# First attention: products for the row maxima in 64 rows, two at a time on the halves of TensorE's rows

## The chip, the cores and the metric

The kernel runs on one core of one Trainium2 chip. A core has five engines that work at the same time and meet through semaphores: TensorE (matmuls, results into PSUM), VectorE, ScalarE, GpSimd and SyncE, which issues transfers. The metric is the device time of one execution in microseconds, and lower is better. In the profile PE is TensorE (PEld its loads of weights), DVE is VectorE, ACT is ScalarE and POOL is GpSimd.

## The reference, cut to what matters

Two layers, each an attention and a mixture of experts. The change lies in the first attention, on 2048 tokens with 16 heads of 64:

```python
q = rope((c_q @ w_up_q.T).reshape(b, s, 16, 64).transpose(0, 2, 1, 3))
k = rope((c_kv @ w_up_k.T).reshape(b, s, 16, 64).transpose(0, 2, 1, 3))
scores = einsum('bhqd,bhkd->bhqk', q, k) / sqrt(64)
attn = softmax(scores, axis=-1)
out = einsum('bhqk,bhkd->bhqd', attn, v)
```

Softmax subtracts some number per query before the exponential. The result does not depend on which number it is, as long as it is close to the row's maximum.

## The kernel before

**Tiles.** Each of the 16 heads takes its queries in 4 chunks of 512 (a *group* g is one head and one chunk, 64 groups), and each group takes its 2048 keys in 16 tiles of 128. A *step* is two key tiles of a group: 8 steps a group (KPAIR), 32 a head (STEPS), 512 in all. Queries and keys are held as float16 pairs, a high and a low half. `q_a` has the high half of q twice, in rows 0 to 63 and again in 64 to 127. `k_a` has the low half of k in rows 0 to 63 and the high half in rows 64 to 127. `k_b` and `q_b` have 65 rows: the high half of k and the low half of q, and in row 64 ones and the shift of each query.

**A step on TensorE** has four parts. Parts 0 and 1 are `score(st, 0)` and `score(st, 1)`: two matmuls each (L600 and L601) of 128 keys by 512 queries. Parts 2 and 3 are `weigh` for the step four earlier (LAG): 12 matmuls each of 64 or 65 columns (L617, L619, L621). ScalarE turns each score tile into exponentials twice (L429, L430), GpSimd subtracts the two for the low half (L380), and `weigh` waits for that.

**The other work** of TensorE is a list of *units* that fill a bank of PSUM, made by `aux_units` and sorted by a time in steps. The units of a step are dealt out to the ends of its four parts. VectorE empties the banks (`empty`) in the same order. There are three banks (AUX = 3) in a ring: unit u uses bank u mod 3, and `aux_free` counts emptied units. Kinds of unit:

- *rope*, two for each chunk of q or k, two matmuls each (L550, L551). VectorE multiplies the first by cosine (L472), the second in place by sine (L475), and adds (L480); ScalarE then makes the high half, GpSimd the low one (L374). They fall at steps 8m+3 (k) and 8m+7 (q).
- *max*, 16 for each group: 128 queries by 512 keys (L568). VectorE reduces each to its row maxima (L494), and after the 16th makes the negated maximum of each query (L510). They run over the steps 8g-12 to 8g-5, before their group begins.
- *shift*, at step 8m+4: four products of one column that turn those maxima into a row (L573); VectorE copies it into row 64 of `q_b` (L497).
- *v*, twice a head; *turn* (L578, step 8m+5) and *out* (L585, step 8m+7), for the four groups of every second head (the odd ones).

VectorE also divides by the sums at step 8m+4 (L518, L520). Before layer 1's turn the kernel has no other matmul of 64 rows or fewer. In layer 1 there are the index scores, with 128 rows at L1644 and 64 rows at L1645, and the scores of far keys (L1607), on alternating 64-row halves and strips of 32 columns.

Of the kernel before, what the change touches and what calls it, by code (L numbers as in the profile page):

```python
# [17 lines left out]
P = 128  # L18
# [3 lines left out]
CH = 512  # L22
NCH = T // CH
# [5 lines left out]
LAT0 = 64  # L29
# [248 lines left out]
KPAIR = KT0 // 2  # L278
STEPS = NCH * KPAIR
ALL = H0 * STEPS  # L280
QT = CH // P
# [5 lines left out]
AUX = 3  # L287
ROPED = 4
QRING = 4
# [12 lines left out]
def aux_units():  # L302

    plan = []
    for h in range(H0):
        for c in range(NCH):
            g, end = NCH * h + c, KPAIR * (NCH * h + c + 1) + LAG
            for kind in "kq":
                plan += [(rope_at(kind, h, c), "rope", (kind, h, c, part)) for part in range(2)]
            plan += [(KPAIR * g - 12.5 + n / 2, "max", (g, n)) for n in range(NCH * QT)]  # L310
            plan += [(KPAIR * g - 3.5, "shift", g), (end, "norm", g)]
            plan += [(end + 1.5, "turn", g), (end + 3, "out", g)] if h % 2 else []
        plan += [(STEPS * h - 15 + 2 * i, "v", (h, i)) for i in range(2)]
    return sorted(plan, key=lambda w: w[0])
# [11 lines left out]
def heads(nc, dram, x, keep):  # L326
    with ExitStack() as ctx:
# [3 lines left out]
        ka = [sb(f"k_a{i}", [P, T], F16) for i in range(2)]  # L331
# [34 lines left out]
        with nc.Block() as block:  # L366
# [167 lines left out]

            @block.tensor
            def _(pe):
                def fill(kind, arg):

                    u = unit_no[kind, arg]
                    bank = aux[u % AUX][:]  # L540
                    if u >= AUX:
                        pe.wait_ge(aux_free, u - AUX + 1)
                    if kind == "rope":
                        of, h, c, part = arg
                        w = keep[("wq", "wq_sw", "wk", "wk_sw")[2 * (of == "k") + part]][:, h * P:(h + 1) * P]
                        hi, lo = (keep["cq1"], keep["cq2"]) if of == "q" else (keep["ck1"], keep["ck2"])
                        cols = slice(c * CH, (c + 1) * CH)
                        if h == 2 and c == 0:
                            pe.wait_ge(weight_ready, len(WEIGHTS))
                        pe.matmul(bank, w, hi[:, cols], start=True, stop=False)  # L550
                        ins = pe.matmul(bank, w, lo[:, cols], start=False, stop=True)  # L551
                    elif kind == "v":
                        h, half = arg
                        if h == 2 and half == 0:
                            pe.wait_ge(weight_ready, len(WEIGHTS))
                        for t in range(8):
                            tok = (8 * half + t) * P
                            w, out = keep["wv"][:, h * DH0:(h + 1) * DH0], bank[:, t * DH0:(t + 1) * DH0]
                            pe.matmul(out, keep["ck1"][:, tok:tok + P], w, start=True, stop=False)
                            ins = pe.matmul(out, keep["ck2"][:, tok:tok + P], w, start=False, stop=True)  # L560
                    elif kind == "max":
                        g, n = arg
                        h, t, c = g // NCH, n % QT, n // QT
                        if n == 0:
                            pe.wait_ge(hi_ready, rope_no["q", h, g % NCH] + 1)
                        if t == 0:
                            pe.wait_ge(lo_ready, rope_no["k", h, c] + 1)
                        ins = pe.matmul(bank, qa[g % QRING][:, t * P:(t + 1) * P], ka[h % 2][:, c * CH:(c + 1) * CH],  # L568
                                        start=True, stop=True)
                    elif kind == "shift":  # L570
                        pe.wait_ge(shift_ready, arg + 1)
                        for t in range(QT):
                            ins = pe.matmul(bank[LAT0:LAT0 + 1, t * P:(t + 1) * P], shift[arg % 2][:, t:t + 1], ident16[:],  # L573
                                            start=True, stop=True)
                    elif kind == "turn":
                        pe.wait_ge(norm_ready, arg + 1)
                        for i in range(QT):
                            ins = pe.transpose(bank[:, i * P:(i + 1) * P],  # L578
                                               heads_out[:, QT * (arg % NCH) + i, :, :].rearrange("p a d -> p (a d)"),
                                               ident[:])  # L580
                    elif kind == "out":
                        pair = arg // NCH // 2
                        pe.wait_ge(aux_free, unit_no["turn", arg] + 1)
                        for i in range(QT):
                            ins = pe.matmul(bank[:, i * P:(i + 1) * P], headsT[:, i * P:(i + 1) * P],  # L585
                                            keep["w_out"][:, pair * D:(pair + 1) * D], start=True, stop=True)
                    ins.then_inc(aux_full, 1)

                def score(n, i):

                    g, h, tile = n // KPAIR, n // STEPS, 2 * n + i
                    if n % KPAIR == 0 and i == 0:
                        pe.wait_ge(lo_ready, rope_no["q", h, g % NCH] + 1)
                        pe.wait_ge(aux_free, unit_no["shift", g] + 1)
                    if tile >= SCORES:
                        pe.wait_ge(probs_ready, tile - SCORES + 1)
                    key = 2 * (n % KPAIR) + i
                    keys = slice(key * P, (key + 1) * P)
                    out = scores[tile % SCORES][:]
                    pe.matmul(out, ka[h % 2][:, keys], qa[g % QRING][:], start=True, stop=False)  # L600
                    pe.matmul(out, kb[h % 2][:, keys], qb[g % QRING][:], start=False, stop=True  # L601
                              ).then_inc(scores_ready, 1)

                def weigh(n, i):

                    g, h, kt = n // KPAIR, n // STEPS, 2 * (n % KPAIR) + i
                    if n % STEPS == 0 and i == 0:
                        pe.wait_ge(aux_free, unit_no["v", (h, 1)] + 1)
                    if kt == 0 and g >= 2:
                        pe.wait_ge(norm_ready, g - 1)  # L610
                    if i == 0:
                        pe.wait_ge(low_ready, n + 1)
                    high, low = v[h % 2][:, kt, 0:DH0 + 1], v[h % 2][:, kt, DH0 + 1:]
                    for t in range(QT):
                        queries = slice(t * P, (t + 1) * P)
                        out = acc[g % 2][:, t * (DH0 + 1):(t + 1) * (DH0 + 1)]
                        pe.matmul(out, probs_hi[:, n % SLOTS, i, queries], high, start=(kt == 0 and t == 0), stop=False,  # L617
                                  skip_group_check=True)
                        pe.matmul(out[:, 0:DH0], probs_hi[:, n % SLOTS, i, queries], low, start=False, stop=False,  # L619
                                  skip_group_check=True)  # L620
                        ins = pe.matmul(out, probs_lo[:, n % SLOTS, i, queries], high, start=False,  # L621
                                        stop=(kt == KT0 - 1), skip_group_check=True)
                    if i:
                        ins.then_inc(probs_used, 1)

                pe.wait_ge(keep["head_w_in"], 2 * 16)
                for kind, arg in in_step([w for w in units if w[1] != "norm"], -1):
                    fill(kind, arg)
                for st in range(ALL):
                    now = in_step([w for w in units if w[1] != "norm"], st)  # L630
                    for part in range(4):
                        if part < 2:
                            score(st, part)
                        elif st >= LAG:
                            weigh(st - LAG, part - 2)
                        for kind, arg in now[part * len(now) // 4:(part + 1) * len(now) // 4]:
                            fill(kind, arg)
                for n in range(ALL - LAG, ALL):
                    for i in range(2):
                        weigh(n, i)  # L640
                for kind, arg in in_step([w for w in units if w[1] != "norm"], ALL):
                    fill(kind, arg)
# [1325 lines left out]
```

## Time and profile before

| what | value |
|---|---|
| median of 3 runs | 2362.13 us (2362.0 to 2366.04) |
| the profiled execution, its own time | 2360.19 us |
| its span, first to last instruction | 2358.3 us |
| mean granted TensorE clock | 0.916 |
| TensorE matmuls busy | 2112.4 us (90%) |
| GpSimd busy | 1843.2 us (78%) |
| VectorE busy | 1792.3 us (76%) |
| ScalarE busy | 1715.6 us (73%) |

Shares are means over stages with different limits. Matmul rows are pipelined: a 512-column row is shown with 0.38 us although the next may start 0.22 us after it, so starts tell more than durations. A granted clock of 1.00 is 2.4 GHz and 0.50 is 1.2 GHz.

### The profile page before, as it was taken

How to read it: one execution, taken by the hardware profiler on the slowest of the kernel's cores; microseconds unless marked ns; L12 is line 12 of the kernel's file. 1: busy time of each engine (PE TensorE's matmuls, PEld its weight loads, DVE VectorE, ACT ScalarE, POOL GpSimd, SP SyncE). 2: the span in 40 equal slices, each digit the busy share in tenths (PEclk: the TensorE clock that was granted, in tenths of full speed). 3: DMA queues.
4: the chain of work that ended last, by engine and by line, in shares of the span. 5: the costliest groups of instructions: out<-in, count | busy, mean ns of one | idle time of the engine just before them, and what ended most of it. 6: DMA issues, size and time to landing. Idle time of an engine off the chain costs nothing. (4 is left out here: it accounts for less than half of the span.)

```text
span 2358.3 us, 56801 instructions
## 1 busy us (share of the span) xinstructions
PE 2112.4 (90%) x22652; PEld 1268.7 (54%) x22652; DVE 1792.3 (76%) x3458; ACT 1715.6 (73%) x3498; POOL 1843.2 (78%) x1255
## 2 busy tenths in 40 slices
PE   5899999999999999999999599764989889888768
PEld 1466666666666666666666366521445444444434
DVE  7788888888888888888886579689877666766224
ACT  4898998988988889889899456452676656565443
POOL 4899999999999999999999456207777777777710
PEclk8999999999999999999999789885899888887779
DMA  4000000000000000000000000111111111111100
GB/s 147 1 2 2 2 2 2 2 2 2 2 2 2 2 2 2 2 2 2 2 2 2 15 18 24 43 29 32 45 35 31 36 31 35 30 31 36 31 24 24
DMA packets 40769, 43.72 MB, mean 19 GB/s; under 512 B 16625, under 2 KB 28737, under 8 KB 40257
## 3 DMA queue, kind: packets, MB, share of 16 engines
q0 software_dynamic: 16384, 16.81, 3.6%
q1 hardware_dynamic: 24128, 23.35, 3.4%
q8 instruction: 178, 2.92, 0.5%
q14 instruction: 79, 0.64, 0.1%
HBM read 34.35 MB, written 1.57 MB: 15 GB/s over the span
## 5 line engine op out<-in xcount | busy, mean ns | idle before, releaser
L380 POOL TENSOR_TENSOR probs_lo<-probs,probs_hi 128x1024 f16<-128x1024 f32 x512 | 1076.1, 2126 | 42.6 <-ACT probs L430 42.1
L494 DVE TENSOR_REDUCE part_max<-aux 128x1 f32<-128x512 f32 x1024 | 677.5, 686 | 91.2 <-PE aux L568 86.8
L429 ACT ACTIVATE probs_hi<-scores 128x512 f16<-128x512 f32 x1024 | 628.2, 613 | 134.1 <-PE scores L601 116.8
L1396 POOL DMA_INDIRECT far<-key_table,placeT x512 | 509.0, 994 | 245.7 <-issue 155.7
L430 ACT ACTIVATE probs<-scores 128x512 f32<-128x512 f32 x1024 | 633.7, 619 | 0.0
L617 PE MATMUL acc<-v,probs_hi 128*128 128x65 f16 x4096 | 451.3, 193 | 2.3 <-POOL probs_lo L380 2.3
L619 PE MATMUL acc<-v,probs_hi 128*128 128x64 f16 x4096 | 452.5, 195 | 0.0
L621 PE MATMUL acc<-v,probs_lo 128*128 128x65 f16 x4096 | 450.8, 192 | 0.0
L617 PEld LDWEIGHTS acc<-v,probs_hi 128*128 128x128 f16 x4096 | 382.6, 96 | 82.6 <-POOL probs_lo L380 2.5
L619 PEld LDWEIGHTS acc<-v,probs_hi 128*128 128x128 f16 x4096 | 380.1, 97 | 75.5
L568 PE MATMUL aux<-k_a,q_a 128*128 128x512 f16 x1024 | 392.3, 383 | 5.0 <-DVE roped L480 2.4
L600 PE MATMUL scores<-q_a,k_a 128*128 128x512 f16 x1024 | 388.9, 380 | 6.6 <-ACT probs L430 6.5
L601 PE MATMUL scores<-q_b,k_b 65*128 65x512 f16 x1024 | 390.0, 381 | 0.0
L621 PEld LDWEIGHTS acc<-v,probs_lo 128*128 128x128 f16 x4096 | 381.7, 99 | 0.0
L601 PEld LDWEIGHTS scores<-q_b,k_b 65*128 65x128 f16 x1024 | 100.1, 98 | 112.6 <-issue 0.5
L568 PEld LDWEIGHTS aux<-k_a,q_a 128*128 128x128 f16 x1024 | 100.1, 98 | 83.0 <-DVE part_max L494 13.8
L1035 DVE TENSOR_TENSOR far_turned<-far,cos_far 128x512 f32<-128x512 f32 x32 | 22.2, 695 | 160.7 <-DMA far<-key_table,placeT 160.6
L600 PEld LDWEIGHTS scores<-q_a,k_a 128*128 128x128 f16 x1024 | 100.4, 98 | 81.6 <-ACT probs L430 26.1
L1415 ACT ACTIVATE farT<-a_turn 128x512 f32<-128x512 f32 x64 | 38.1, 596 | 130.4 <-PE a_turn L1577 130.2
L846 POOL TENSOR_TENSOR e_hid_lo<-e_hid,e_hid_hi 128x512 f16<-128x512 f32 x64 | 74.2, 1160 | 63.4 <-ACT e_hid_hi L802 63.4
L1577 PE MATMUL a_turn<-ident,far 128*128 128x128 f32 x256 | 52.3, 338 | 66.2 <-DVE far L1041 65.0
L472 DVE TENSOR_TENSOR rope_term<-aux,cos 128x512 f32<-128x512 f32 x128 | 88.5, 691 | 26.2 <-PE aux L551 23.2
(296 smaller groups left out, 4051.2 us busy)
## 6 DMA issues: line engine op xcount, KB each, us to landing
far<-key_table,placeT POOLq DMA_INDIRECT x512, 2.4
qT<-qT SPq DMA_DIRECT2D x16, 256.0 KB
e_w<-in_e_w SPq DMA_DIRECT2D x48, 64.0 KB, 1.9
x<-in_x SPq DMA_DIRECT2D x4, 256.0 KB, 4.0
cos<-in_cos SPq DMA_DIRECT2D x1, 1024.0 KB, 6.5
sin<-in_sin SPq DMA_DIRECT2D x1, 1024.0 KB, 8.6
e_w<-in_e_w SPq DMA_DIRECT2D x2, 512.0 KB, 4.2
out<-x SPq DMA_DIRECT2D x4, 256.0 KB, 2.7
```

Source lines behind the costliest of these rows:

```text
L380: pool.tensor_tensor(probs_lo[:, slot], probs[:, wide], probs_hi[:, slot], ALU.subtract).then_inc(low_ready, 1)
L429: act.activation(probs_hi[:, slot, i], bank, ACT.Exp, scale=float(DH0) ** -0.5)
L430: act.activation(probs[:, wide, i], bank, ACT.Exp, scale=float(DH0) ** -0.5).then_inc(probs_ready, 1)
L472: dve.tensor_tensor(term[r % 2][:], bank, keep["cos"][:, cols], ALU.mult).then_inc(aux_free, 1)
L494: dve.tensor_reduce(part_max[g % 2][:, n % QT, n // QT:n // QT + 1], bank, AX.X, ALU.max).then_inc(aux_free, 1)
L568: ins = pe.matmul(bank, qa[g % QRING][:, t * P:(t + 1) * P], ka[h % 2][:, c * CH:(c + 1) * CH], start=True, stop=True)
L600: pe.matmul(out, ka[h % 2][:, keys], qa[g % QRING][:], start=True, stop=False)
L601: pe.matmul(out, kb[h % 2][:, keys], qb[g % QRING][:], start=False, stop=True).then_inc(scores_ready, 1)
L617: pe.matmul(out, probs_hi[:, n % SLOTS, i, queries], high, start=(kt == 0 and t == 0), stop=False, skip_group_check=True)
L619: pe.matmul(out[:, 0:DH0], probs_hi[:, n % SLOTS, i, queries], low, start=False, stop=False, skip_group_check=True)
L621: ins = pe.matmul(out, probs_lo[:, n % SLOTS, i, queries], high, start=False, stop=(kt == KT0 - 1), skip_group_check=True)
L1396: pool.indirect_dma_start(far[m][:, i, :], None, keep["table"], bass.IndirectOffsetOnAxis(ap=placeT[t % PLACES][:, i:i + 1], axis=0)).then ...
```

## The change

Four edits. In the plan, the times of the 16 maxima of a group go in pairs: n // 2 in place of n / 2, so the odd ones move half a step earlier. On TensorE a pair of max units is issued at the place of the first: two matmuls of 64 rows, the first on rows 0 to 63 (high k from `k_b`), the second on rows 64 to 127 (high k from `k_a`), into two successive banks; it waits until both banks are free. The maxima are thus of high times high, without the low half of k; the shift that they give changes a little, the softmax does not. Of a rope of k the maxima wait for ScalarE's high half (`hi_ready`) and no longer for GpSimd's low half. That wait moves to `score`, in the first group of each head.

```diff
-            plan += [(KPAIR * g - 12.5 + n / 2, "max", (g, n)) for n in range(NCH * QT)]
+            plan += [(KPAIR * g - 12.5 + n // 2, "max", (g, n)) for n in range(NCH * QT)]
...
+                def fill_maxima(u, g, n):
+
+                    h, t, c = g // NCH, n % QT, n // QT
+                    if u + 1 >= AUX:
+                        pe.wait_ge(aux_free, u + 1 - AUX + 1)
+                    if n == 0:
+                        pe.wait_ge(hi_ready, rope_no["q", h, g % NCH] + 1)
+                    if t == 0:
+                        pe.wait_ge(hi_ready, rope_no["k", h, c] + 1)
+                    for half, keys in enumerate((kb[h % 2], ka[h % 2])):
+                        rows, queries = slice(LAT0 * half, LAT0 * half + LAT0), slice((t + half) * P, (t + half + 1) * P)
+                        pe.matmul(aux[(u + half) % AUX][:], qa[g % QRING][rows, queries],
+                                  keys[rows, c * CH:(c + 1) * CH], start=True, stop=True).then_inc(aux_full, 1)
+
                 def fill(kind, arg):
 
                     u = unit_no[kind, arg]
                     bank = aux[u % AUX][:]
+                    if kind == "max":
+                        if arg[1] % 2 == 0:
+                            fill_maxima(u, *arg)
+                        return
                     if u >= AUX:
                         pe.wait_ge(aux_free, u - AUX + 1)
...
-                    elif kind == "max":
-                        g, n = arg
-                        h, t, c = g // NCH, n % QT, n // QT
-                        if n == 0:
-                            pe.wait_ge(hi_ready, rope_no["q", h, g % NCH] + 1)
-                        if t == 0:
-                            pe.wait_ge(lo_ready, rope_no["k", h, c] + 1)
-                        ins = pe.matmul(bank, qa[g % QRING][:, t * P:(t + 1) * P], ka[h % 2][:, c * CH:(c + 1) * CH],
-                                        start=True, stop=True)
...
+                    if g % NCH == 0 and key % QT == 0:
+                        pe.wait_ge(lo_ready, rope_no["k", h, key // QT] + 1)
```

## Rows read from the trace of the kernel before

**Rows 1.** Busy time of each engine in a stretch, granted clock, DMA.
```profile
600.00:800.00 200.00, 198.61 (x2714) 126.86 (x2713) 172.45 (x284) 181.36 (x363) 195.09 (x104) 1.00 0.01 2
```

**Rows 2.** Timeline of PE in one step: start us, us, what.
```profile
606.82 0.38 PE L600 MATMUL scores<-q_a,k_a 128*128 128x512 f16 x1
...
607.26 0.38 PE L568 MATMUL aux<-k_a,q_a 128*128 128x512 f16 x1
607.47 0.19 PE L617 MATMUL acc<-v,probs_hi 128*128 128x65 f16 x1
...
607.81 0.19 PE L621 MATMUL acc<-v,probs_lo 128*128 128x65 f16 x1
607.93 0.38 PE L573 MATMUL aux<-ident,shift 128*1 128x128 f16 x4
608.25 0.20 PE L617 MATMUL acc<-v,probs_hi 128*128 128x65 f16 x1
```

**Rows 3.** Timeline of PE: a q rope, an output product, the same rope later.
```profile
771.12 0.38 PE L550 MATMUL aux<-cq,wq 128*128 128x512 f16 x1
771.34 0.38 PE L551 MATMUL aux<-cq,wq 128*128 128x512 f16 x1
...
849.44 1.05 PE L585 MATMUL aux<-w_out,headsT 128*128 128x128 f32 x8
850.33 0.38 PE L600 MATMUL scores<-q_a,k_a 128*128 128x512 f16 x1
...
928.07 0.38 PE L550 MATMUL aux<-cq,wq 128*128 128x512 f16 x1
```

**Rows 4.** Timeline of POOL, from 604 us.
```profile
604.72 1.16 POOL L374 TENSOR_TENSOR q_b<-roped,q_a 64x512 f16<-64x512 f32 x1
605.85 8.39 POOL L380 TENSOR_TENSOR probs_lo<-probs,probs_hi 128x1024 f16<-128x1024 f32 x4
```

**Rows 5.** Timeline of PE in layer 1: index scores and far scores.
```profile
1721.92 0.39 PE L1644 MATMUL a_idx<-ki_hi,qi 128*128 128x512 f16 x1
1722.25 0.39 PE L1645 MATMUL a_idx<-ki_lo,qi 64*128 64x512 f16 x1
1722.57 0.34 PE L1599 MATMUL a_score<-mask,unit 128*128 128x384 bf16 x1
...
1723.46 0.42 PE L1607 MATMUL a_score<-farT,qT 64*32 64x128 f32 x8
...
1724.74 0.38 PE L1644 MATMUL a_idx<-ki_hi,qi 128*128 128x512 f16 x1
1725.05 0.39 PE L1645 MATMUL a_idx<-ki_lo,qi 64*128 64x512 f16 x1
```

**Rows 6.** One line's instructions, 1690 to 1692 us: durations in ns, min/median/max.
```profile
L1607 PE MATMUL a_score<-farT,qT x8: 269/281/294, 1690.9 to 1691.0; 64*32 64x128 f32 x8
```

**Rows 7.** Timeline of DVE at a q rope and after a k rope.
```profile
771.75 0.69 DVE L472 TENSOR_TENSOR rope_term<-aux,cos 128x512 f32<-128x512 f32 x1 [0.54 <-PE aux L551]
772.55 0.70 DVE L475 TENSOR_TENSOR aux<-aux,sin 128x512 f32<-128x512 f32 x1
...
773.99 1.88 DVE L494 TENSOR_REDUCE part_max<-aux 128x1 f32<-128x512 f32 x3
...
783.69 0.17 DVE L518 RECIPROCAL inv<-acc 128x4 f32<-128x4 f32 x1
...
784.24 0.68 DVE L494 TENSOR_REDUCE part_max<-aux 128x1 f32<-128x512 f32 x1
784.95 0.69 DVE L497 CAST q_b<-aux 1x512 f16<-1x512 f32 x1
```

**Rows 8.** Waits, 200 to 1200 us: us in total, times, longest us.
```profile
PEld aux L568 <- DVE part_max L494: 2.7, 13, 0.2
PEld aux L568 <- DVE roped L480: 2.3, 12, 0.2
```

**Rows 9.** Timeline of DVE ahead of the first step.
```profile
50.51 4.86 DVE L494 TENSOR_REDUCE part_max<-aux 128x1 f32<-128x512 f32 x8
```

## The prediction

> **What bounds the kernel now.** I first cut the first attention into stretches. In 200 us of it TensorE's busy time is 198.6 us at a granted clock of 1.00 (the 2.4 GHz level), GpSimd's 195.1, VectorE's 172.5, ScalarE's 181.4 [rows 1]. Busy matmul rows overlap, so I read the starts in the timeline instead: a 512-column matmul follows another after 0.22 us (score pair 606.82 to 607.26, maximum to the next matmul 0.21), and the 12 small products of one weighing part take 0.37 [rows 2]. Matmuls stand end to end, and nothing but a rare wait lies between. The reader is to see that TensorE's order of instructions is the path here: what is added to or taken from it moves the end.
>
> How far a gain can go is GpSimd's matter. A 64-step round of two heads takes 156.95 us (first rope matmul of one chunk at 771.12, of the same chunk two heads on at 928.07 [rows 3]). Eight such rounds, 1256 us, are the 16 heads, over half of the span. GpSimd needs for a round 64 low halves at 8.39 / 4 = 2.10 us and 16 rope halves at 1.13 (604.72 to 605.85) [rows 4], 152.5 us in all. So with TensorE out of the way a round could lose 4.4 us, and the eight 36 us.
>
> **The matmuls themselves.** Removed: 1024 matmuls of 128 rows x 512 columns (64 groups of 16), two a step, 0.217 each by spacing [rows 2], so 0.434 us a pair. Put in: two of 64 rows on the two halves of the array's rows. The array's shape thus changes before each pair and after it. The trace shows that change with the same operand types in layer 1's index scores, also at granted clock 1.00. From a 128-row to a 64-row matmul of 512 columns the start is 0.31 us later (1724.74 to 1725.05), where two of one shape are 0.217 apart: 0.10 for the way in. From the 64-row one to the next 128-row one it is 0.32 (1722.25 to 1722.57): 0.10 for the way out. The first matmul after a change takes another 0.01 (0.33 from 1721.92) [rows 5]. The first attention has such a change too, into the one-column shift products at L573 and back; there it is 0.12 in place of 0.03, and 0.32 in place of 0.22 for four of 128 columns [rows 2]. So a pair costs 0.10 + d + 0.217 + 0.10 + 0.01 = 0.427 + d, with d the distance of its two starts.
>
> No row shows d for two 64-row matmuls on the same 128 columns. Nearest: the eight matmuls of L1607, on 64-row halves and 32-column strips, lie within 0.42 us [rows 5] though each lasts 0.27 to 0.29 [rows 6], so different row halves do run at once; (0.42 - 0.28) / 7 leaves at most 0.02 us from start to start. Bounds: d = 0 (a gain of 0.007 a pair, 4 us over 512 pairs) and d = 0.217, one after the other. I take d near the row, 0.01: the pair costs 0.437, what it cost before within 2 us in all. **Net change of matmul time: 0.** With d at 0.03 it is +0.02 a pair, 11 us.
>
> The Trainium skill ("TensorE: Matmul & The Clock Gate", Part 3) gives about 4 ns for each further tile of such a pack. By it the sum would be 3 us lower than with my d; no run here shows it yet.
>
> **The banks.** Here lies what I expect to decide. `aux` has three banks. Before, unit u waits until unit u-3 has been emptied; VectorE may be three units behind. Now the pair (u, u+1) waits at its first matmul until u-2 is emptied, so VectorE may have one unit pending. VectorE is that far behind after every rope. Its prices: an operation starts 0.41 after the start of the matmul that fills its bank (771.34 to 771.75); sine product and addition take 1.44 until the next can start (772.55 to 773.99); reduces follow each other by 0.60 (1.88 for three, the last 0.68) [rows 3, 7]. A bank is free 0.68 after its reduce began, and I allow 0.06 until TensorE starts.
>
> Take step 8m+7 of an even head; its units become rope 0, rope 1, pair, in parts 0, 1, 2. From the step's start: scores 0.44, rope to 0.87, scores to 1.31, rope to 1.74 (its second matmul at 1.52), weighing to 2.11, pair at 2.20, weighing from 2.53 to 2.91. In step 8m+0: scores to 3.78, next pair could start at 3.88. VectorE: sine at 1.52 + 0.41 = 1.94, reduces A at 3.38 and B at 3.98. A's bank is free at 4.06, TensorE goes on at 4.12: **0.24 late**. What is queued behind it is everything on TensorE; then ScalarE's exponentials and GpSimd wait too.
>
> Step 8m+3 (k rope) is alike, with the reduction to the shift ahead of A (0.08): A at 3.46, B at 4.06, free at 4.74. Step 8m+4 has the shift between (0.41), so the pair could start at 3.78 + 0.41 + 0.38 + 0.10 = 4.66, and needs B: 4.80, **0.14 late**. After B VectorE normalises (0.55, 783.69 to 784.24) and copies the shift (about 0.7) [rows 7] before it reduces C at 5.92; C is free at 6.66 with the allowance, while in an even head step 8m+5's pair could start at 5.50 + 0.87 + 0.10 = 6.47: **0.19 late**. In an odd head the turn and one more weighing part stand in between (0.81) and the wait is gone.
>
> In an odd head step 8m+7 begins with the output product (0.89, 849.44 to 850.33) [rows 3] and moves the pair to the last part. Scores and output to 1.32, scores to 1.75, rope to 2.19, weighing to 2.56, rope to 2.99 (second matmul 2.77), weighing to 3.36, pair at 3.46 and out at 3.78; scores to 4.66, next pair could start at 4.76. VectorE: sine at 3.19, A at 4.63, free 5.31, TensorE at 5.37: **0.61 late**.
>
> Per round: 4 x (0.24 + 0.14 + 0.19) + 4 x (0.61 + 0.14) = 5.28 us. Before, such waits of the maxima come to 5.0 us in 1000 [rows 8]. Some 7.75 of the eight rounds carry maxima: **+41 us**. Each stall is a difference of two long sums; 0.1 either way on each of the 20 in a round is 16 us over the eight.
>
> **The rest.** Ahead of step 0 VectorE reduces without a gap (4.86 us for 8 [rows 9]); a pair there may come a little late at the lower clock: 0 to 2 us, I take 1. The maxima no longer wait for GpSimd's low k rows, and scores do; the rope of a chunk is planned six steps or more ahead of either, so both cost nothing, and if that cover were gone, one 1.13 us half. The last products of a group come half a step earlier, and the shift is due later: nothing. No transfer is issued or moved, and GpSimd's and SyncE's queues keep their order.
>
> **Sum.** 2360.2 (profiled execution) + 41 + 0 + 1 = 2402; the runs shown lie 2 us higher, so 2404. Its own range: d from 0 to 0.03 and stalls 16 off, 2384 to 2431.
>
> **The rivals.**
> 1. *The halves do not run at once* (the change doesn't do what it says). Pair 0.217 dearer, 512 x 0.207 beyond my d = +106 us; TensorE then reaches the banks later and the stalls shrink to 0.03 and 0.40, 1.7 a round, 13 us: 2482. For it: no row has two matmuls on the same columns at once. Against: L1607's eight.
> 2. *No price for the change of shape*, so that the pair costs 0.217: 13.9 us a round are gained on TensorE, but it comes to the banks sooner: stalls of 0.55 + 0.45 + 0.40 and 0.92 + 0.45 + 0.19, 11.8 a round. Net -2.1 a round, 2347. Below about 0.35 a pair the matmul gain outweighs the stalls (0.66 us over 8 pairs is 0.083), and the time falls. Against: the way in and out in [rows 5], at every such place at this clock. "TensorEngine Tiling (Array Packing)" in the Trainium skill (Theoretical Speedup) has up to 2x for a dimension of 64 or less; by that alone TensorE's share would be this rival's.
> 3. *The bank waits are hidden*, because VectorE's chain is shorter than I add up, with the pair at its old price: 2363. For it: before, almost no wait shows. Against: before, the ring allowed one more unit behind.
>
> **Chances.** Bank waits at an unchanged pair price 0.66; rival 1 0.12; rival 2 0.11; rival 3 0.11. What a measurement can tell from no change is 0.2%, 4.7 us. Slower 0.78, same 0.11, faster 0.11. The range for 8 in 10 takes rival 1 in and starts above rival 3: 2364 to 2486.
>
> **What would show it.** In the profile after: the pair's starts under 0.03 apart, 0.31 after a 512-column matmul ahead and 0.32 before the next; rows "maxima wait for part_max or roped" grown from 5 us to some 35 to 45 per 1000 us, with single waits of 0.15 to 0.6 and at steps 8m+0, 8m+4, 8m+5 only; a round of 162 us; GpSimd's idle time grown by the same. Two starts 0.2 apart mean rival 1; a pair that costs 0.25 rival 2. I am wrong altogether if the stalls are there and the round is not longer.

## The result, and the profile after

The changed kernel takes 2407.13 us (median of 8 runs, 2404.98 to 2414.31), the kernel before 2362.41 in the same comparison: a ratio of 1.019, 95% interval 1.0175 to 1.0205. It is slower by 44.7 us. The profiled execution after took 2408.89 us with a span of 2407.0; its mean granted clock is 0.917, against 0.916 before, so over the whole execution the clock is not what changed.

First the same cut as in [rows 1], 200 us of the first attention, after: each engine's busy time, then the granted clock.

```profile
600.00:800.00 200.00, 191.80 (x2628) 112.16 (x2625) 163.23 (x276) 172.67 (x344) 186.72 (x99) 1.00 0.01 2
```

All engines are less busy than in [rows 1], at the same clock of 1.00. TensorE has lost 6.8 us of 200, and the others follow it by 8 to 9. Where no engine grew, something is being waited for.

The same q rope as in [rows 3], and the same one two heads later, in TensorE's timeline after. (The maxima are now L548, the ropes L568 and L569, the scores L611 and L612, weighing L628 to L632.)

```profile
779.98 0.38 PE L568 MATMUL aux<-cq,wq 128*128 128x512 f16 x1
...
943.20 0.38 PE L568 MATMUL aux<-cq,wq 128*128 128x512 f16 x1
```

A round of 64 steps is 163.22 us, where [rows 3] give 156.95. Rounds counted from the first weighing of a group are 162.85 to 163.22 after and 156.75 to 157.23 before.

Next the pair without a wait and with one: TensorE after, in step 8m+7 of an even head and in step 8m+0 behind it.

```profile
781.62 0.19 PE L632 MATMUL acc<-v,probs_lo 128*128 128x65 f16 x1
781.75 0.39 PE L548 MATMUL aux<-k_b,q_a 64*128 64x512 f16 x1
781.75 0.39 PE L548 MATMUL aux<-k_a,q_a 64*128 64x512 f16 x1
782.07 0.20 PE L628 MATMUL acc<-v,probs_hi 128*128 128x65 f16 x1
...
783.10 0.38 PE L612 MATMUL scores<-q_b,k_b 65*128 65x512 f16 x1
783.66 0.39 PE L548 MATMUL aux<-k_b,q_a 64*128 64x512 f16 x1 [0.18 <-DVE part_max L494]
783.66 0.39 PE L548 MATMUL aux<-k_a,q_a 64*128 64x512 f16 x1
783.98 0.20 PE L628 MATMUL acc<-v,probs_hi 128*128 128x65 f16 x1
```

The two halves start together (3 to 4 ns apart over the round). From the pair's start it is 0.32 to the next start, and 0.10 for the way in lies ahead of it; two single matmuls in place of the pair would add 0.434. Into it, 783.10 to 783.66 is 0.56 us; without a wait it is 0.31, as the next rows show. So 0.25 is the wait, and it ends on part_max, VectorE's reduction.

What VectorE does then, its timeline after, at the q rope of that place and from the k rope before step 8m+4 on:

```profile
782.32 0.69 DVE L480 TENSOR_TENSOR roped<-aux,rope_term 128x512 f32<-128x512 f32 x1
782.92 2.48 DVE L494 TENSOR_REDUCE part_max<-aux 128x1 f32<-128x512 f32 x4
...
792.25 1.28 DVE L494 TENSOR_REDUCE part_max<-aux 128x1 f32<-128x512 f32 x2
793.44 0.17 DVE L518 RECIPROCAL inv<-acc 128x4 f32<-128x4 f32 x1
793.65 0.42 DVE L520 TENSOR_TENSOR heads_out<-acc,inv 128x256 f32<-128x256 f32 x1
794.11 0.69 DVE L497 CAST q_b<-aux 1x512 f16<-1x512 f32 x1
794.83 1.89 DVE L494 TENSOR_REDUCE part_max<-aux 128x1 f32<-128x512 f32 x3
```

The pair of 781.75 filled two banks; VectorE began with the first of them at 782.92, when the rope's addition had begun 0.60 earlier. That bank is free at about 783.60, and the pair starts at 783.66. The reductions are not slower than in [rows 7]; they only come when they always came, and now TensorE has to wait for the first of them.

The worst place, step 8m+0 behind an odd head, TensorE's timeline after:

```profile
864.17 0.38 PE L612 MATMUL scores<-q_b,k_b 65*128 65x512 f16 x1
865.10 0.39 PE L548 MATMUL aux<-k_b,q_a 64*128 64x512 f16 x1 [0.55 <-DVE part_max L494]
865.10 0.39 PE L548 MATMUL aux<-k_a,q_a 64*128 64x512 f16 x1
865.42 0.20 PE L628 MATMUL acc<-v,probs_hi 128*128 128x65 f16 x1
...
866.82 0.38 PE L612 MATMUL scores<-q_b,k_b 65*128 65x512 f16 x1
867.13 0.39 PE L548 MATMUL aux<-k_b,q_a 64*128 64x512 f16 x1
867.14 0.39 PE L548 MATMUL aux<-k_a,q_a 64*128 64x512 f16 x1
867.46 0.20 PE L628 MATMUL acc<-v,probs_hi 128*128 128x65 f16 x1
```

864.17 to 865.10 is 0.93, so the wait is 0.62. The pair of 867.13 is one without a wait: 0.31 in, 0.32 out.

The waits of the maxima, 200 to 1200 us, as in [rows 8] (us in total, times, longest):

```profile
PEld aux L548 <- DVE part_max L494: 125.0, 257, 1.0
...
PE aux L548 <- DVE part_max L494: 28.0, 87, 0.6
...
PEld aux L548 <- DVE roped L480: 7.0, 13, 0.5
...
PE aux L548 <- DVE roped L480: 5.4, 13, 0.4
```

These rows need care. The weight load of a pair (PEld) idles over the change of shape too and has that put down to VectorE; a version shown below, in which no pair waits at all, still has 82.4 us in this row. The PE rows, 33.4 us, count from the modelled end of the matmul before and are too low: 0.18 at 783.66, where the starts give 0.25. The starts say it: in most rounds they are 8.3 us beyond what the same steps take without a wait (8.6 in the two rounds of 163.2), and 1.7 before.

And the page's groups after, with idle time last:

```profile
L380 POOL TENSOR_TENSOR probs_lo<-probs,probs_hi 128x1024 f16<-128x1024 f32 x512 | 1080.1, 2127 | 85.9 <-ACT probs L430 82.6
...
L548 PE MATMUL aux<-k_b,q_a 64*128 64x512 f16 x512 | 200.9, 392 | 57.1 <-DVE part_max L494 42.1
L548 PE MATMUL aux<-k_a,q_a 64*128 64x512 f16 x512 | 200.9, 392 | 0.0
```

GpSimd's idle time ahead of the low halves was 42.6 us before: the 43 us that it grew by are those that the first attention grew by.

### The profile page after: what moved, and what is told of

Same layout as the page of the kernel before. It is cut to its first block and busy times, and to the rows that moved or that the text cites. A ratio compares the mean times of both kernels' runs of the same rounds, so it can differ in the third digit from the quotient of the medians.

```text
span 2407.0 us, 56864 instructions
## 1 busy us (share of the span) xinstructions
PE 2108.6 (88%) x22652; PEld 1201.5 (50%) x22652; DVE 1767.9 (73%) x3458; ACT 1717.7 (71%) x3498; POOL 1845.4 (77%) x1255
## 5 line engine op out<-in xcount | busy, mean ns | idle before, releaser
L494 DVE TENSOR_REDUCE part_max<-aux 128x1 f32<-128x512 f32 x1024 | 647.9, 682 | 111.8 <-PE aux L548 108.5
L628 PE MATMUL acc<-v,probs_hi 128*128 128x65 f16 x4096 | 456.9, 194 | 2.0 <-POOL probs_lo L380 2.0
L632 PE MATMUL acc<-v,probs_lo 128*128 128x65 f16 x4096 | 450.6, 192 | 0.0
L628 PEld LDWEIGHTS acc<-v,probs_hi 128*128 128x128 f16 x4096 | 374.1, 96 | 131.1 <-issue 95.0
L611 PE MATMUL scores<-q_a,k_a 128*128 128x512 f16 x1024 | 388.8, 380 | 5.9 <-ACT probs L430 5.8
L612 PE MATMUL scores<-q_b,k_b 65*128 65x512 f16 x1024 | 390.0, 381 | 0.0
L632 PEld LDWEIGHTS acc<-v,probs_lo 128*128 128x128 f16 x4096 | 382.7, 99 | 0.0
L548 PE MATMUL aux<-k_b,q_a 64*128 64x512 f16 x512 | 200.9, 392 | 57.1 <-DVE part_max L494 42.1
L548 PE MATMUL aux<-k_a,q_a 64*128 64x512 f16 x512 | 200.9, 392 | 0.0
L548 PEld LDWEIGHTS aux<-k_b,q_a 64*128 64x128 f16 x512 | 47.4, 93 | 206.3 <-DVE part_max L494 172.0
L611 PEld LDWEIGHTS scores<-q_a,k_a 128*128 128x128 f16 x1024 | 99.9, 98 | 80.2 <-ACT probs L430 13.8
L612 PEld LDWEIGHTS scores<-q_b,k_b 65*128 65x128 f16 x1024 | 99.8, 97 | 56.8 <-issue 0.3
```

What stands on the lines that cost most here:

```text
L494: dve.tensor_reduce(part_max[g % 2][:, n % QT, n // QT:n // QT + 1], bank, AX.X, ALU.max).then_inc(aux_free, 1)
L548: pe.matmul(aux[(u + half) % AUX][:], qa[g % QRING][rows, queries], keys[rows, c * CH:(c + 1) * CH], start=True, stop=True).then_inc(aux_f ...
```

## The experiments

**The pair, kept at 128 rows.** Is it the shapes that cost, or the wait for two banks?

```diff
-                        pe.wait_ge(hi_ready, rope_no["k", h, c] + 1)
-                    for half, keys in enumerate((kb[h % 2], ka[h % 2])):
-                        rows, queries = slice(LAT0 * half, LAT0 * half + LAT0), slice((t + half) * P, (t + half + 1) * P)
-                        pe.matmul(aux[(u + half) % AUX][:], qa[g % QRING][rows, queries],
-                                  keys[rows, c * CH:(c + 1) * CH], start=True, stop=True).then_inc(aux_full, 1)
+                        pe.wait_ge(lo_ready, rope_no["k", h, c] + 1)
+                    for half in range(2):
+                        queries = slice((t + half) * P, (t + half + 1) * P)
+                        pe.matmul(aux[(u + half) % AUX][:], qa[g % QRING][:, queries],
+                                  ka[h % 2][:, c * CH:(c + 1) * CH], start=True, stop=True).then_inc(aux_full, 1)
```

> The pair is issued as in the changed kernel, at the same places and behind the same wait for two free banks, but its two matmuls keep 128 rows and the array's shape never changes for them. Theory (the two-bank wait makes the whole loss, and running at once is worth just what the two changes of shape cost): a pair then costs 0.217 + 0.217 = 0.434 us, as the 64-row pair does, the waits stay, and the time is that of the changed kernel, 2400 to 2412. Rival (the 64-row matmuls or the changes of shape make the loss): 2360 to 2368. A round of two heads 162 to 163.5 us by the theory, 157 by the rival.

2424.78 us (2422.18 to 2432.64), ratio 1.0287 (1.0257 to 1.0316) to a kernel before of 2359.93. The products take in the low half of k again and so wait for it as before; no row of the waits has TensorE waiting for that half. The loss is there with no change of shape, and it is larger, so the shapes are not its cause. My own number was missed by 13 us: a round is 164.97, 2.1 more than after. The worst place in this kernel, TensorE's timeline:

```profile
709.00 0.38 PE L612 MATMUL scores<-q_b,k_b 65*128 65x512 f16 x1
709.92 0.61 PE L548 MATMUL aux<-k_a,q_a 128*128 128x512 f16 x2 [0.55 <-DVE part_max L494]
710.37 0.19 PE L628 MATMUL acc<-v,probs_hi 128*128 128x65 f16 x1
```

The first of the pair starts 0.92 after the last score product, as in the changed kernel (0.93); but from there it is 0.45 to the weighing, not 0.32. In both kernels each of the 105 pairs that wait behind a score product starts 0.06 us after the end of a reduction. So a pair of 64 rows has its way in (0.10) behind it when the bank comes free; a pair of 128 rows has no way in to hide, and its whole price follows the wait. 28 pairs of a round wait, in this kernel as in the changed one. At 20 of them the wait is longer by 0.09 (0.71 for 0.62, 0.34 for 0.25, 0.22 for 0.13), at the eight of step 8m+5 it is not; those 20 make 1.9 us, the 0.007 that 64 pairs cost more 0.45, and the shift's own waits are 0.2 shorter: 2.1, as seen.

**Pairs ahead of the ropes.** All else as after; only the times of the maxima in the plan move half a step.

```diff
-            plan += [(KPAIR * g - 12.5 + n // 2, "max", (g, n)) for n in range(NCH * QT)]
+            plan += [(KPAIR * g - 13 + n // 2, "max", (g, n)) for n in range(NCH * QT)]
```

> The changed kernel with one edit: the pair's time in the plan is half a step earlier, so in the steps with a rope the pair is issued ahead of the two rope units and not behind them. When the next pair is due, the unit that it waits for is then the first rope or a pair a whole step old. Theory (bank waits): the waits of the maxima fall from 16 to under 2 us per 100 us, some 0.1 us a group stays, and the time is 2352 to 2372. Rival (changes of shape): nothing changes but the place, 2395 to 2410.

2372.45 us (2368.49 to 2375.43), ratio 1.006 (1.0039 to 1.008): just beyond the upper edge of what I expected, and far from the rival. A round is 157.83: 5 of the 6 us are gone with pairs, matmuls and banks untouched. The same q rope in two successive rounds there:

```profile
761.99 0.38 PE L568 MATMUL aux<-cq,wq 128*128 128x512 f16 x1
...
919.82 0.38 PE L568 MATMUL aux<-cq,wq 128*128 128x512 f16 x1
```

What remains are stalls of 3.3 us a round: 0.18 at each of six pairs of step 8m+5, and 1.05 around each of the two v products. Ahead of the rounds it is no better than the changed kernel: its first weighing is at 77.6 us, where it was at 72.4 before.

**The order of the plan alone.** The kernel before with single products of 128 rows, and the odd ones half a step earlier.

```diff
-            plan += [(KPAIR * g - 12.5 + n / 2, "max", (g, n)) for n in range(NCH * QT)]
+            plan += [(KPAIR * g - 12.5 + n // 2, "max", (g, n)) for n in range(NCH * QT)]
```

> The kernel before with the change's edit of the plan alone: the times of the maxima go in pairs, but each is still its own 128-row matmul at its own place, and waits for its own bank, that of the unit three back. Theory (the wait for two banks): no more than 0.2% either way, 2357 to 2368. Rival (the new order alone brings the maxima too close behind the ropes): 2385 or more.

2363.1 us (2357.99 to 2369.55), ratio 1.0011 (0.9995 to 1.0026); a round of 156.80. The order costs nothing that the times can tell.

**Single products of 64 rows.** The kernel before, each maximum by one product of 64 rows on alternating halves of the array's rows, half a step apart; like the changed kernel it leaves the low half of k out of the maxima.

```diff
-                        ins = pe.matmul(bank, qa[g % QRING][:, t * P:(t + 1) * P], ka[h % 2][:, c * CH:(c + 1) * CH],
-                                        start=True, stop=True)
+                        rows, keys = slice(LAT0 * (n % 2), LAT0 * (n % 2) + LAT0), (ka if n % 2 else kb)[h % 2]
+                        ins = pe.matmul(bank, qa[g % QRING][rows, t * P:(t + 1) * P], keys[rows, c * CH:(c + 1) * CH],
+                                        start=True, stop=True)
```

> The kernel before, order and waits as they were, but each maximum is one 64-row matmul, even ones on rows 0 to 63, odd ones on rows 64 to 127, never two together. Theory: each pays the way in and out alone, 0.10 + 0.217 + 0.10 + 0.01 in place of 0.217, so 1024 x 0.21 = +215 us: 2560 to 2580. Rival (the change of shape costs little here, or is hidden): under 2450. The products leave out the low half of k, as in the changed kernel.

2551.61 us in a single execution, 8 us under what I had expected and far over the rival. A round is 182.17, 25.4 over before, which is 0.199 for each of its 128 products. TensorE's timeline there (maxima at L569, scores at L601 and L602):

```profile
699.81 0.38 PE L602 MATMUL scores<-q_b,k_b 65*128 65x512 f16 x1
700.12 0.39 PE L569 MATMUL aux<-k_a,q_a 64*128 64x512 f16 x1
700.44 0.39 PE L601 MATMUL scores<-q_a,k_a 128*128 128x512 f16 x1
```

0.31 in and 0.32 out against 0.22: the price of layer 1 [rows 5] holds on this ring, and it is paid once for each change, whether one product stands between the two changes or a pair.

**Both products on one half.** The changed kernel, with the second product of a pair on rows 0 to 63 as well.

```diff
-                    for half, keys in enumerate((kb[h % 2], ka[h % 2])):
-                        rows, queries = slice(LAT0 * half, LAT0 * half + LAT0), slice((t + half) * P, (t + half + 1) * P)
+                    for half in range(2):
+                        keys, rows, queries = kb[h % 2], slice(0, LAT0), slice((t + half) * P, (t + half + 1) * P)
```

> The changed kernel, but both matmuls of a pair are on rows 0 to 63, with the same data otherwise. Theory (the two halves run at once, the same half does not): the second starts 0.217 us after the first and not 0.003, so each pair costs 0.214 more, 110 us over 512; TensorE then comes later to the banks and some 4 us a round of the waits goes, 31 us in all: 2470 to 2500, a round of 172 to 174. Rival (the two starts are close for another reason, such as that 64 rows fill only half of the array): 2400 to 2415.

2471.92 us in a single execution, as expected; the round, 171.73, lies just under what was expected. This is what rival 1 would have been (2482 in the prediction), and it is not what the changed kernel does. A pair in this kernel:

```profile
704.22 0.19 PE L632 MATMUL acc<-v,probs_lo 128*128 128x65 f16 x1
704.34 0.60 PE L548 MATMUL aux<-k_b,q_a 64*128 64x512 f16 x2
704.87 0.20 PE L628 MATMUL acc<-v,probs_hi 128*128 128x65 f16 x1
```

0.53 from the pair's start to the next matmul, 0.21 more than the 0.32 behind the pair of 781.75 in the changed kernel. Of these two kernels, the products overlap only in the one that has them on different halves.

**The pairs in a better order.** The changed kernel with pairs ahead of the ropes, the shift right behind a pair, the second v product five steps later, and single products of 128 rows ahead of step 0.

```diff
-            plan += [(KPAIR * g - 12.5 + n // 2, "max", (g, n)) for n in range(NCH * QT)]
-            plan += [(KPAIR * g - 3.5, "shift", g), (end, "norm", g)]
+            plan += [(KPAIR * g - 13 + n // 2, "max", (g, n)) for n in range(NCH * QT)]
+            plan += [(KPAIR * g - 2.9, "shift", g), (end, "norm", g)]
...
-        plan += [(STEPS * h - 15 + 2 * i, "v", (h, i)) for i in range(2)]
+        plan += [(STEPS * h - 15 + 7 * i, "v", (h, i)) for i in range(2)]
...
-                    if kind == "max":
+                    if kind == "max" and KPAIR * arg[0] - 13 + arg[1] // 2 >= 0:
...
+                    kinds = [kind for kind, _ in now]
+                    paired = [arg for kind, arg in now if kind == "shift"] if kinds[:3] == ["max", "max", "shift"] else []
...
-                        for kind, arg in now[part * len(now) // 4:(part + 1) * len(now) // 4]:
-                            fill(kind, arg)
+                        dealt = now[part * len(now) // 4:(part + 1) * len(now) // 4]
+                        for kind, arg in dealt:
+                            if kind != "shift" or not paired:
+                                fill(kind, arg)
+                            if paired and kind == "max" and arg[1] % 2 == 0:
+                                fill("shift", paired[0])
...
```

> From pair_first, with what still waits there moved: the shift goes behind the pair of step 8m+5, in the same part, so the array goes straight from the one shape into the other; the second v unit of a head goes from step 8m+3 to 8m+0; ahead of step 0 the maxima stay single 128-row products. Theory: the round's waits of 3.2 us fall under 0.5, eight changes of shape a round fall away (0.8 us), the prologue loses the 4 to 5 us of pair_first: a round of 154 to 154.5, 2335 to 2348. Rival (GpSimd or ScalarE takes over as soon as TensorE stops waiting): a round stays at 156 to 157 and the time at 2355 to 2365.

2370.37 us (2364.81 to 2379.49), ratio 1.0036 (1.0019 to 1.0054): missed by 22 us, and no better than the version with nothing but pairs first; a round is 157.80. The first weighing is at 76.5 us, 1.1 earlier than with the pairs there, where 4 to 5 were expected. TensorE's timeline there, the pair and the shift behind it:

```profile
714.39 0.38 PE L621 MATMUL scores<-q_b,k_b 65*128 65x512 f16 x1
715.15 0.39 PE L548 MATMUL aux<-k_b,q_a 64*128 64x512 f16 x1 [0.37 <-DVE part_max L494]
715.15 0.39 PE L548 MATMUL aux<-k_a,q_a 64*128 64x512 f16 x1
715.74 0.38 PE L591 MATMUL aux<-ident,shift 128*1 128x128 f16 x4 [0.20 <-DVE part_max L494]
716.06 0.39 PE L620 MATMUL scores<-q_a,k_a 128*128 128x512 f16 x1
```

The shift takes the bank of the unit three before it, and that is the second product of the pair before. So it waits until VectorE is through with that one: 0.59 behind the pair, not 0.32. And at four places in a round the pair itself waits 0.44 (0.76 for 0.31 here). Less these waits, 2.2 and 1.8 us, the round would be 153.8, near the 154 to 154.5 expected; so the rival, GpSimd or ScalarE, is not what held it up. My theory had only counted the pairs as those who wait for banks.

**Single products in that order.** The same plan with the single products of 128 rows and the waits of the kernel before.

```diff
-            plan += [(KPAIR * g - 12.5 + n / 2, "max", (g, n)) for n in range(NCH * QT)]
-            plan += [(KPAIR * g - 3.5, "shift", g), (end, "norm", g)]
+            plan += [(KPAIR * g - 13 + n / 2, "max", (g, n)) for n in range(NCH * QT)]
+            plan += [(KPAIR * g - 2.9, "shift", g), (end, "norm", g)]
...
-        plan += [(STEPS * h - 15 + 2 * i, "v", (h, i)) for i in range(2)]
+        plan += [(STEPS * h - 15 + 7 * i, "v", (h, i)) for i in range(2)]
```

> The same places in the plan (maxima ahead of the ropes, shift and v moved) on the kernel before, with its single 128-row maxima and its waits for one bank each. Theory: only the waits that the kernel before has of its own go (1.7 us a round), a round of 155 to 155.5, 2345 to 2353; against order_pairs this shows what the pairs bring once nothing waits, about 1 us a round. Rival (pairs bring nothing, or cost): no slower than order_pairs.

2351.46 us (2349.17 to 2357.39), ratio 0.9958 (0.9944 to 0.9973): as expected, and faster than both kernels. A round is 155.15, of which 0.2 is waiting. That is 1.6 less than before, and what went are waits that the kernel before had of its own, 1.3 us of them the shift's behind the two v products.

**Pairs with no wait left.** The pairs in the better order once more, but dealt out as in the changed kernel and with the shift at least one other piece of work away from any pair. The plan's edit, set against the pairs' better order above:

```diff
-            plan += [(KPAIR * g - 2.9, "shift", g), (end, "norm", g)]
+            plan += [(KPAIR * g - (1.9 if g >= 2 and (g - 2) // NCH % 2 else 2.9), "shift", g), (end, "norm", g)]
```

> The pairs of the changed kernel in all rounds but the prologue's (which keeps single products over 128 rows), each pair placed ahead of the q ropes, and VectorE's shift kept at least one unit away from the pair, so that no pair and no shift needs a bank whose maximum is still to come. Theory (a pair costs as much as two single products, and only the banks' waits cost): stalls of 0.1 to 0.3 us and 154.6 us of work in a round of 64 steps, 154.7 to 155.0 us, and 2345 to 2356 us in all, level with the same order with single products (2351), as the pairs bring at most 0.45 us a round. Rival (another wait takes the place of the one removed, of the banks or of GpSimd): a round of 156.5 us or more, 2360 us or more. Second rival (a pair out of all waits does run in less time than two single products): a round under 153, under 2335 us.

2344.96 us (2342.57 to 2352.93), ratio 0.9949 (0.9933 to 0.9965), at the lower edge of what was expected; a round of 154.70, within it. TensorE's timeline there, one of its pairs:

```profile
712.21 0.38 PE L621 MATMUL scores<-q_b,k_b 65*128 65x512 f16 x1
712.52 0.39 PE L548 MATMUL aux<-k_b,q_a 64*128 64x512 f16 x1
712.52 0.39 PE L548 MATMUL aux<-k_a,q_a 64*128 64x512 f16 x1
712.84 0.20 PE L637 MATMUL acc<-v,probs_hi 128*128 128x65 f16 x1
```

And the row of its weight loads' waits, 200 to 1200 us (us in total, times, longest):

```profile
PEld aux L548 <- DVE part_max L494: 82.4, 193, 0.4
```

All 64 pairs of the round I went through come 0.31 to 0.32 after a score product: none waits for a bank, whatever the 82.4 us of that row say. Against single products in the like order the round is 0.45 us shorter, of which 0.2 is waiting that the single products still have; so the halves bring at most 7 ns for each of 64 pairs; the times of the two versions (intervals 0.9944 to 0.9973 and 0.9933 to 0.9965) can't be told apart. What makes both faster than the kernel before is the place of the units.

## Why the prediction was right, and where its steps missed

The forecast was 2404 us, 2384 to 2431 for its own case; 2407.13 was measured. The mechanism is the one forecast: the pairs cost nearly what the single products did, and the wait for two banks stops TensorE. That the time came out 3 us off is also luck, as several sizes were off and cancelled in part.

**The price of a pair** was right within 0.01 us. By the starts after: 0.31 in, 0.003 to 0.004 between, 0.32 out, 0.01 on the first matmul behind: 0.427 against 0.434 for two singles. The distance d had been taken at 0.01 from L1607 [rows 5, 6]; it is 3 to 4 ns, near the lower bound. That is 4 us over the kernel that I gave away. The Trainium skill ("TensorE: Matmul & The Clock Gate", Part 3) has about 4 ns for each further tile, which the prediction set beside its d; the trace agrees with the page.

**The stalls** were mostly right in size and in place, but for the two v products. In a round, forecast and measured by the starts:

| where | forecast | measured |
|---|---|---|
| step 8m+0, even head | 0.24 | 0.25 |
| step 8m+0, odd head | 0.61 | 0.62 |
| step 8m+4 | 0.14 | 0.13 |
| step 8m+5, even head | 0.19 | 0.32 |
| step 8m+5, odd head | 0 | 0.11 |
| around the v products, a round | 0 | 2.0 (before: 1.3) |
| sum of a round, above the 1.7 of before | 5.3 | 6.5 |

The step that failed is the sum for step 8m+5, in its term "normalises (0.55)". In the rows after, the second reduction of 792.25 begins at 792.85, the copy of the shift at 794.11 and the next reduction at 794.83: 1.98, where the prediction had 1.86 (4.06 to 5.92). Normalising takes 0.67 when the copy follows, as the copy starts only 0.46 behind L520. The 0.12 went into the wait in full. In the odd head it made one where I saw none: there the turn stands between, so the pair waits for the second product of step 8m+4, and by the prediction's own numbers that bank is free at 7.26 for a pair that could start at 7.28. VectorE and TensorE after, in an odd head:

```profile
876.62 1.29 DVE L494 TENSOR_REDUCE part_max<-aux 128x1 f32<-128x512 f32 x2
877.96 0.39 PE L548 MATMUL aux<-k_b,q_a 64*128 64x512 f16 x1
```

The pair comes right behind the second of these two reductions. The "at steps 8m+0, 8m+4, 8m+5 only" missed as well: the units of v, two in each head, hold up pairs too, and I had not gone through them.

**How many rounds.** I took 5.28 us times 7.75. Measured, six full rounds grew by 36.9 us (6.15 each), the first by 4.1 and the rest behind them by 1.8: 42.8, or 7.0 full rounds. The last pair that waits is in step 488 of 512, as the last ropes are in step 487; I had counted on to the last maxima. The larger stalls, the cheaper pair and the fewer rounds cancel to 42.8 for a forecast of 41.

**The prologue** missed: the first weighing is at 76.1 us after and at 72.4 before, +3.7, where I took 1 and allowed 2. In [rows 9] VectorE does eight reductions in 4.86 us without a gap; after, the same eight:

```profile
51.07 5.45 DVE L494 TENSOR_REDUCE part_max<-aux 128x1 f32<-128x512 f32 x8
```

That is 0.59 more, here and on the block of eight before it, and 0.3 on the one behind. The products of all three stand ahead of step 0, where few other matmuls stand between one pair and the next. The same stretch after, by engine as in [rows 1]:

```profile
45.00:60.00 15.00, 7.91 (x26) 1.58 (x26) 14.22 (x23) 5.31 (x5) 15.00 (x7) 0.50 0.00 1
60.00:70.00 10.00, 7.54 (x26) 2.07 (x24) 8.06 (x13) 4.23 (x8) 2.21 (x2) 0.67 0.00 0
```

TensorE is busy for 7.9 of the 15 us at a granted clock of 0.50 (1.2 GHz); before, it was 12.8 at a mean of 0.61, and 0.86 in the ten behind them, where it is 0.67 now. But the kernel with the order alone has its first weighing at 75.1 too, and 1.1 us of its delay is there before its first reduction (44.52 us, where it is 43.43 before and 43.59 after). So up to 1.6 of the 3.7 may come from the order and not from the pairs; it was not split further.

**The rest** held: the order of the plan is worth nothing by itself (2363.1), and no row after has the scores waiting for GpSimd's low k rows. Of the waits the prediction wanted "some 35 to 45" us per 1000: the PE rows show 33.4, the starts some 52.

**The sum** in spans of the profiled executions: 42.8 in the weighed rounds, 3.7 ahead of them, 2.2 behind, 48.7, which is 2408.89 less 2360.19. The 2.2 behind lie in work that the change does not touch; over the profiled executions of all the kernels here that work takes 1037 to 1051 us. **The rivals:** the first falls by the starts, and measured by itself it is 2472; the second by the 0.31 and 0.32, and by 0.199 us for each single product of 64 rows; the third by the stalls.

## What to carry to other kernels

Two products of 64 rows on the two halves of the array pay only for what they save above the two changes of shape around them: here 0.217 saved against 0.21 paid, so a lone pair is a draw, and whether several pairs in a row would gain was not tried. A unit that takes two buffers of a ring of three leaves its consumer one unit of slack instead of two; before such a change, go through the consumer's chain behind its longest piece of other work, for the unit itself and for every other unit on the ring. When stalls of that sort appear, try moving the units first: half a step won back 35 us here, and the order alone, with no change to a matmul, made the kernel 0.4% faster than it had been.

## What the runs showed of the hardware

A wait hides the way into a changed shape: a stalled pair of 64 rows goes on 0.32 us behind its start, a stalled pair of 128 rows 0.45. The Trainium skill ("TensorEngine Tiling (Array Packing)", Key Properties) says that a change of tiling mode drains TensorE; the starts fit that, at 0.10 us in and 0.10 us out, in layer 1 and on this ring alike, with nothing further to pay for the second tile. Two products on the same 128 columns and different row halves, into two banks, start 3 to 4 ns apart; on the same half the second adds 0.21.
